# Attention over the channels and positions of 16 images: the order of two images' chains, the kinds of tiles and the place of the W row

## The diff under test

Six things. Image 1's chain is a stream of its own (`C`) on each engine, with its own columns of every small tile and other PSUM banks for its early steps, and the new plans put its first steps among the last of image 0's. The W row is no longer broadcast by TensorE from `wcol` and copied by ScalarE: GpSimd multiplies the U row by the negated group means. `ainv` is no longer multiplied into the query before the key's matmuls but after them. VectorE sums image 1's products one tile at a time, where it took two, and GpSimd makes two more of the products. 32 tiles are turned instead of 36, and the laid ones are 5 b, 18 c, 9 d instead of 10, 11, 7. The row dots write two `junk` tiles in turn. All plans are new.

```diff
 KINDS = (
-    ("aaaa", "bccd", "aaaa", "bbcd", "aaaa", "bccd", "aaaa", "bbcd"),
-    ("aaaa", "bccd", "aaaa", "bbcd", "aaaa", "bccd", "aaaa", "aaaa"),
+    ("bccc", "aaaa", "ccdd", "aaaa", "aaaa", "bbcd", "cccd", "aaaa"),
+    ("aaaa", "ccdd", "aaaa", "bbcc", "aaaa", "ccdd", "aaaa", "cccd"),
 )
-POOLED = (3, 2, 3, 2, 3, 2, 3, 2)
+POOLED = ((3, 2, 3, 2, 3, 2, 3, 2), (3, 3, 3, 2, 3, 3, 3, 2))
+
+ADDED = (2, 1)
...
 PLANS = dict(
     pe=(
-        "17L c L c L c 4L c L t 8c 2L c L c L c 2L c 2L t 2c 2t c t 2c t c 2t x 2c x b c 2t x c x b 8c b c 2b c t c t "
-        "b c 2t 2b x 2c 2t x c b 2c 2b c b 2t x 2t x b 2t x b x 3b 2t 2b 2t b x b 2t x 2t x b x 3b 2t b 2t x 2b x 2b "
-        "2t b x b x 4b"
+        "17L 2c 2L c 4L c t 8c 2L c 2L c L c 2L c 2L t 2c 2C c t c C t c x t x C t b 2t 8C x b C x 2b C 2t C 2b C t "
+        "2b 2t 2C x b C x C t b C t 2b 2t x b x b 3t b t x b x b t 2b 2t b t x b x 3t b t x 2b x 2b 3t 2b x 2b x 2b"
     ),
...
     pool=(
-        "22L c 18L c 4d c 2d 2m 3s 2d s m c 3s m s m s 5d s d s m 2s 2m 3s m 3s 2m 2s"
+        "21L c 21L 2c C 6d s 3m 3s 2m 2s C 2d s C s m d 2m s m 3s 2d m d m 2s 5d s d s 2m 2s m s m s 2m s m 2s"
     ),
 )
...
+        early = (small, square_ps[1])
...
 @block.gpsimd
-                pool.wait_ge(scored, PAIRS * (n - 2) + t // 2 + 1)
+                pool.wait_ge(scored, QUAD * (n - 2) + t + 1)
...
+            def chain(image):
...
+                pool.wait_ge(ev["row"], image + 1)
+                pool.wait_ge(ev["shift_stat"], image + 1)
+                g.tensor_tensor(rows[:, image, W_ROW, :].rearrange("p (g e) -> p g e", e=GROUP),
+                                rows[:, image, U_ROW, :].rearrange("p (g e) -> p g e", e=GROUP),
+                                shift_stat[:, image, :].unsqueeze(2).to_broadcast([P, GROUPS, GROUP]), ALU.mult
+                                ).then_inc(ev["shift_row"], 1)
...
 @block.scalar
-                    act.wait_ge(ev["row_ps"], 2 * image + 2)
-                    s.activation(rows[:, image, W_ROW, :], wide[:], ACT.Copy).then_inc(ev["row"], 1)
+                act.wait_ge(ev["y_cent"], image + 1)
+                s.activation(shift_stat[:, image, :], shift_at(image), ACT.Copy).then_inc(ev["shift_stat"], 1)
...
 @block.tensor
-                    pe.wait_ge(ev["q_inv"], image + 1)
-                    for h in range(H):
-                        last = mm(small[:, A_AT + h:A_AT + h + 1], qrow[:, h * P:(h + 1) * P], ainv[:], ...)
+                pe.wait_ge(ev["q_exp"], image + 1)
+                for h in range(H):
+                    mm(small[:, A_AT + h:A_AT + h + 1], qrow[:, h * P:(h + 1) * P], ones[0:1, 0:1], ...)
+                mm(small[:, A_AT + H:A_AT + H + 1], ones[0:1, :], asum[:], ...).then_inc(ev["a_ps"], 1)
...
-                    pe.wait_ge(ev["row"], 2 * image + 1)
-                    broad_row(wide, wcol, image).then_inc(ev["row_ps"], 1)
...
 @block.vector
-                            dve.wait_ge(multiplied, pooled + min(POOLED[q], 2 * pair + 2))
+                        step = ADDED[image]
+                        for lo in range(0, QUAD, step):
+                            dve.wait_ge(multiplied, pooled + min(POOLED[image][q], lo + step))
...
-                        if n:
-                            dve.wait_ge(row_dotted, n)
-                        v.tensor_tensor_reduce(out=junk[:], in0=xs[:, image, at, :], in1=key_row[image][:], ...)
+                        if n > 1:
+                            dve.wait_ge(row_dotted, n - 1)
+                        v.tensor_tensor_reduce(out=junk[:, n % 2, :], in0=xs[:, image, at, :], in1=key_row[image][:], ...)
```

More of the change, by code:

```diff
@@ L92 @@
 EVENTS = (
-    "sums_x", "gs", "group_ps", "neg_mean", "mean_sq", "mean_wq", "var", "rs", "rows_ps", "rows", "weighed_s", "logits",
-    "lmax", "max_ps", "max_neg", "probs", "mass_ps", "mass_inv", "means_ps", "masked", "cols", "half_rs", "y_cent",
-    "weighted_ps", "weighted", "pooled_ps", "pooled_sum", "pooled_c", "pooled", "v_ps", "v", "z_ps", "z", "z_sq", "z_var_ps",
+    "sums_x", "gs", "group_ps", "neg_mean", "mean_sq", "mean_wq", "var", "rs", "rows_ps", "weighed_s", "logits",
+    "lmax", "max_ps", "max_neg", "probs", "mass_ps", "mass_inv", "means_ps", "masked", "cols", "half_rs", "y_cent", "shift_stat",
+    "weighted_ps", "weighted", "pooled_ps", "pooled_sum", "pooled_c", "pooled", "v_ps", "v", "z_ps", "z", "z_sq",
+    "z_var_ps",
     "z_var", "z_rstd", "z_gamma", "z_beta", "z_tanh", "u", "w", "y_mean", "q_ps", "q_min", "q_exp", "q_inv", "a_ps",
-    "a", "key_ps", "key", "v_col", "wk", "wk_all", "const_ps", "key_bias", "row_ps", "row", "key_row",
+    "a", "key_ps", "key", "v_col", "wk", "wk_all", "const_ps", "key_bias", "row_ps", "row", "shift_row", "key_row",
 )
-GROUP_AT, BIAS_AT, MASS_AT, POOL_AT, ZVAR_AT, A_AT, CONST_AT, WK_AT = 0, 4, 8, 12, 20, 24, 28, 40
+GROUP_AT, BIAS_AT, MASS_AT, ZVAR_AT, A_AT, CONST_AT, WK_AT = 0, 4, 8, 20, 24, 28, 40
 ROWS_AT, MAX_AT, QUERY_AT = 44, 128, 256
@@ L154, in build @@
         bq2_row = sb("bq2_row", [1, D])
[L155 to L169, removed]
+        gs = sb("gs", [P, IMAGES, 2 * GROUPS])
+        neg_mean = sb("neg_mean", [GROUPS, IMAGES])
+        mean_sq = sb("mean_sq", [GROUPS, IMAGES])
+        group_var = sb("group_var", [GROUPS, IMAGES])
+        rs_one = sb("rs_one", [GROUPS + 1, IMAGES])
+        spread = sb("spread", [GROUPS + 1, IMAGES, GROUPS + 1])
+        picked = sb("picked", [P, IMAGES, 2 * J, PER])
+        cols = sb("cols", [P, IMAGES, 2 * J])
+        half_rs = sb("half_rs", [P, IMAGES, J])
+        logits = sb("logits", [P, IMAGES, TILES])
+        lmax = sb("lmax", [P, IMAGES])
+        neg_max = sb("neg_max", [P, IMAGES])
+        prob = sb("prob", [P, IMAGES, TILES])
+        mass = sb("mass", [P, IMAGES])
+        inv_mass = sb("inv_mass", [P, IMAGES])
         pool_c = sb("pool_c", [P, J])
@@ L188, in build @@
         asum = sb("asum", [1, 1])
[L189 to L190 removed]
+        ainv = sb("ainv", [P, 1])
+        acol = sb("acol", [P, H + 1])
         key = sb("key", [P, IMAGES, J])
@@ L243, in one_of, with mean_at, shift_at, neg_m @@
             return columns_at.rearrange("p (o r) -> p o r", r=SAME)[:, 0:blocks, 0]
+        def mean_at(image):
+            return sum_ps[image][:, 0:J]
+        def shift_at(image):
+            return sum_ps[image][:, GROUPS:2 * GROUPS]
+        def neg_m(image):
+            return cols[:, image, 0:J]
+        def rs_col(image):
+            return cols[:, image, J:2 * J]
         def shift_slot(n):
@@ L284, in _ @@
             sp.wait_ge(cleared, 1)
-            sp.dma_start(spread[GROUPS:GROUPS + 1, GROUPS:GROUPS + 1], w["ch_wq_b"].rearrange("(o d) -> o d", o=1)
-                         ).then_inc(bias_in, 16)
+            for image in range(IMAGES):
+                sp.dma_start(spread[GROUPS:GROUPS + 1, image, GROUPS:GROUPS + 1],
+                             w["ch_wq_b"].rearrange("(o d) -> o d", o=1)).then_inc(bias_in, 16)
             sp.dma_start(bq2_row[:], w["sp_wq_b"].rearrange("(o d) -> o d", o=1)).then_inc(bias_in, 16)
@@ L332, in _ @@
             pool.wait_ge(cleared, 1)
-            g.affine_select(out=spread[0:GROUPS, 0:GROUPS], in_=spread[0:GROUPS, 0:GROUPS], compare_op=ALU.not_equal,
-                            fill=1.0, base=0, pattern=[[-1, GROUPS]], channel_multiplier=1).then_inc(made, 1)
+            for image in range(IMAGES):
+                g.affine_select(out=spread[0:GROUPS, image, 0:GROUPS], in_=spread[0:GROUPS, image, 0:GROUPS],
+                                compare_op=ALU.not_equal, fill=1.0, base=0, pattern=[[-1, GROUPS]],
+                                channel_multiplier=1).then_inc(made, 1)
             g.affine_select(out=ident[:], in_=ident[:], compare_op=ALU.not_equal, fill=1.0, base=0, pattern=[[-1, P]],
@@ L347, in multiply @@
                         n = quad_no(image, q)
-                        for t in range(POOLED[q]):
+                        for t in range(POOLED[image][q]):
                             pool.wait_ge(loaded[image][q], 16)
@@ L357, in multiply @@
                             yield
[L359 to L367, removed]
+            def chain(image):
+                pool.wait_ge(ev["var"], image + 1)
+                g.tensor_tensor(rs_one[0:GROUPS, image:image + 1], group_var[:, image:image + 1], halves[0:GROUPS, :],
+                                ALU.pow).then_inc(ev["rs"], 1)
+                yield
+                pool.wait_ge(ev["z_var"], image + 1)
+                g.tensor_tensor(zrstd[:], zvar[:], halves[:], ALU.pow).then_inc(ev["z_rstd"], 1)
+                yield
+                pool.wait_ge(ev["row"], image + 1)
[4 more added lines that the diff above has]
+                                ).then_inc(ev["shift_row"], 1)
+                yield
             def direct():
                 for n, (image, q, t) in enumerate(DIRECT):
-                    pool.wait_ge(ev["row"], 2 * image + 2)
```

(71 more changed lines are left out.)

474 lines of the change are left out of this document (233 added, 241 removed), and 3 rows, old and new, of the table dve.

## What the kernel has to compute

```python
x = x + _ref(_gn(x))                                # _gn: 32 groups of 16 channels, mean and variance per image

def _ref(x, ...):                                   # b, n = h*w positions, c = 512, c2 = 256
    ch_wv = (x @ ch_wv_w + ch_wv_b)                 # b n c2
    ch_wq = softmax(x @ ch_wq_w + ch_wq_b, axis=1)  # b n 1, over the positions
    ch_wz = einsum('bnd,bno->bd', ch_wv, ch_wq) @ ch_wz_w + ch_wz_b
    channel_weight = sigmoid(layernorm(ch_wz) * ln_gamma + ln_beta)
    channel_out = channel_weight * x
    sp_wv = channel_out @ sp_wv_w + sp_wv_b
    sp_wq = softmax(mean(channel_out @ sp_wq_w + sp_wq_b, over positions), axis=-1)
    sp_wz = einsum('bd,bnd->bn', sp_wq, sp_wv)
    return sigmoid(sp_wz) * channel_out
```

## The kernel as it stood

| | before |
|---|---|
| time of three runs | 176.47 us median (174.33, 176.47, 176.92) |
| the profiled execution | 177.74 us, span of its slowest core 175.7 us |
| spans of the 8 cores | 168.6 to 175.7 us, granted clock 0.987 to 0.941 |
| busy, slowest core | PE 138.1 us (79%), DVE 133.9 (76%), POOL 113.2 (64%), ACT 106.4 (61%) |
| DMA | 18.89 MB read, 16.78 MB written |

### Profiler output for the unedited kernel

How to read it: one execution, slowest core, us unless ns; L and a number is a source line. 1 busy time by engine, 2 the same in 40 slices (tenths; PEclk the granted TensorE clock), 3 DMA queues, 4 the chain that set the end, 5 groups by cost and what they waited for, 6 DMA issues and landing times. The chain is left out here.

```text
span 175.7 us, 2927 instructions; the slowest of 8 cores (168.6 to 175.7 us)
## 1 busy us (share of the span) xinstructions
PE 138.1 (79%) x994; PEld 75.2 (43%) x994; DVE 133.9 (76%) x255; ACT 106.4 (61%) x178; POOL 113.2 (64%) x106
## 2 busy tenths in 40 slices
PE   4097766787898896699799999789886697888840
PEld 1020111142232552298645259459653674456420
DVE  4088899699998899935766869994999993873760
ACT  2526485775496170376636129699298699999410
POOL 3548999895679487005955733929999459559400
PEclk9999999999999999889855999999999699999995
DMA  3999999999999810000000008356082285586694
GB/s 101 256 304 321 321 352 343 347 338 299 331 296 330 335 43 0 0 0 0 4 0 0 0 4 330 149 231 250 2 366 112 123 354 242 239 330 269 272 379 190
DMA packets 7429, 35.86 MB, mean 204 GB/s; under 512 B 884, under 2 KB 1909, under 8 KB 3702
## 3 DMA queue, kind: packets, MB, share of 16 engines
q1 hardware_dynamic: 7414, 35.67, 56.2%
HBM read 18.89 MB, written 16.78 MB: 203 GB/s over the span
## 5 line engine op out<-in xcount | busy, mean ns | idle before, releaser
L355 POOL TENSOR_TENSOR prods<-xs,wq_all 128x512 f32<-128x512 f32 x40 | 50.0, 1285 | 15.6 <-DVE scores L770 8.4
L420 ACT ACTIVATE ring<-xs 128x1024 f32<-128x1024 f32 x32 | 32.2, 1049 | 21.9 <-DMA xs<-x 21.9
L398 POOL TENSOR_TENSOR xs<-xs,prods 128x512 f32<-128x512 f32 x21 | 28.6, 1372 | 16.2 <-DVE xs L936 11.7
L770 DVE TENSOR_REDUCE scores<-prods 128x64 f32<-128x1024 f32 x32 | 38.0, 1209 | 1.2 <-POOL prods L355 1.1
L927 DVE SCALAR_TENSOR_TENSOR xs<-bank,gate,xs 128x512 f32<-128x512 f32 x36 | 26.1, 744 | 8.4 <-ACT gate L498 4.1
L481 ACT ACTIVATE ring<-bank,wcol,ucol 128x512 f32<-128x512 f32 x36 | 26.4, 773 | 8.7 <-PE bank L695 5.4
L695 PE MATMUL bank<-ident,xs 128*128 128x128 f32 x144 | 23.8, 303 | 2.6 <-ACT ring L481 2.3
L730 PE MATMUL bank<-ident,ring 128*128 128x128 f32 x144 | 22.3, 290 | 4.5 <-DVE xs L927 4.4
L568 PE MATMUL bank<-ring,ones 128*32 128x512 f32 x128 | 18.1, 640 | 7.4 <-ACT ring L420 7.4
L907 DVE CUSTOM_DVE_ANT_0 junk<-xs,bank,wk_all 128x512 bf16<-128x512 f32 x28 | 20.8, 742 | 2.0 <-DVE tdot L907 1.7
L730 PEld LDWEIGHTS bank<-ident,ring 128*128 128x128 f32 x144 | 16.9, 148 | 11.5 <-DVE xs L927 6.6
(11 more groups left out here) (133 smaller groups left out, 162.5 us busy)
## 6 DMA issues: line engine op xcount, KB each, us to landing
xs<-x SPq DMA_DIRECT2D x15, 1024.0 KB, 20.7
out<-xs SPq DMA_DIRECT2D x14, 1024.0 KB, 4.4
out<-xs SPq DMA_DIRECT2D x8, 256.0 KB, 3.8
xs<-x SPq DMA_DIRECT2D x2, 512.0 KB, 5.7
wv<-ch_wv_w SPq DMA_DIRECT2D x1, 512.0 KB, 34.0
wz<-ch_wz_w SPq DMA_DIRECT2D x1, 512.0 KB, 31.2
wq<-sp_wq_w SPq DMA_DIRECT2D x1, 512.0 KB, 19.1
wv2t<-sp_wv_w_t SPq DMA_DIRECT2D x1, 512.0 KB, 19.2
```

What stands on the lines that cost most here:

```text
L355: g.tensor_tensor(prods[:, n % 2 * QUAD + t, :], xs[:, image, q * QUAD + t, :], wq_all[:], ALU.mult).then_inc(multiplied, 1)
L398: g.tensor_tensor(dst, dst, shift_slot(n), ALU.add).then_inc(shifted, 1)
L420: s.activation(ring[:, at:at + 2, :], xs[:, image, q * QUAD + 2 * half:q * QUAD + 2 * half + 2, :], ACT.Square).then_inc(squared, 1)
L770: v.tensor_reduce(scores[:, image, first:first + 2, 0:GROUPS], prods[:, at + 2 * pair:at + 2 * pair + 2, :].rearrange("p t (g e) -> p t g ...
```

## A guess before measuring

Neither DMA nor one engine but image 1's chain was taken to bound the kernel. GpSimd's start at 79, 80 of work, 5 of waits and about 5 for the last store gave 169 to 170; predicted 169.5 us, range 164.5 to 175.5.

## Measured

Run time went up by 1.2%.

| | before | changed |
|---|---|---|
| time, 20 runs each | 176.90 us median (174.33 to 178.29) | 178.56 us median (176.29 to 180.16) |
| ratio | | 1.0119, 95% interval 1.0066 to 1.0171: slower by 1.2% |
| the profiled execution | 177.74 us, span of the slowest core 175.7 | 177.58 us, span of the slowest core (core 3) 175.9 |
| busy, slowest core | PE 138.1, DVE 133.9, POOL 113.2, ACT 106.4 us | PE 142.9, DVE 134.8, POOL 134.9, ACT 105.8 us |

The changed kernel was also run on a second chip, where it took 180.08 us beside 178.55.

The account below looks back on a forecast made before the run.

Parts of the forecast that it names:

- The head start: Image 1's statistics, logits and weighing placed among image 0's last steps; not all of the gain was expected to reach the end.
- Image 1's chain bounds the kernel, and its `rs_one` comes 12 to 15 us earlier: Image 1's chain, running behind image 0's, holds the work; its `rs_one`, at 85.94 us before, moves 12 to 15 us earlier.
- The end of the chain comes 10 to 15 us earlier, near 112 us: Image 1's last chain step on ACT, the W row, at 122.44 us before, moves 10 to 15 us earlier, near 112.
- Image 0's W row no longer waits, and GpSimd starts its finishing work at 79 us: GpSimd, which waited 11.64 us until 80.78, makes that row itself in about 1.3 us and starts finishing at about 79.
- GpSimd's finishing work grows from 60.6 to 77.4 us: Finishing laid tiles on GpSimd: 60.6 us with 10 b, 11 c, 7 d; 77.4 with 5 b, 18 c, 9 d.
- 79 + 80 + 5 of waits + 5 for the last store make 169 to 170 us: GpSimd's start at about 79, its work of 80, waits of 5 and about 5 for the last store: 169 to 170 us.
- The other side: GpSimd becomes the bottleneck with 4 us of waits in three or four places, 181 us: GpSimd's c and d tiles wait for ACT's gains and VectorE's sums, ending at 181 us; slower was given 0.08.

## Afterwards

### Why the prediction was wrong

The prediction was 169.5 us and faster; measured were 178.56 beside 176.90 us, slower by 1.2%.

**The main cause.** The head start was nearly used up before it reached the step that matters, and the changed kernel's cores lost more clock. In both kernels, on all eight cores of the profiled executions, the end comes 56 to 59 us after image 1's U row is made, the step that its finished tiles wait for. The change brought the early statistics of that chain (`rs_one`) 11 us forward, from 85.9 to 74.8 us in the median of eight cores, but the U row came at 115.9 us where it had come at 115.0. Nor did the tail get shorter, as GpSimd was given more finishing work, which now fills it: 19.84 of 20 us between 130 and 150, 13.13 before.

At like clock something of the gain is left. The one core of the changed kernel that kept the full clock up to 150 us took 166.8 us; the six cores of before without a long fall took 168.6 to 172.4. The three with a fall to 0.50 and no 0.81 took 169.7 to 172.0 us, the two such cores of before 175.7 each. So at like clock the change is worth 2 to 6 us, by few cores. But the fall to 0.50 came to seven of eight cores, where before it came to two, and four cores had 0.81 besides and took 173.9 to 175.9. The kernel's time is that of its slowest core, and in all 31 runs of the changed kernel whose cores were read the slowest had a mean clock under 0.84. In the 22 of them taken with the result 108 of 176 cores were under 0.84 and took 175.8 us in the median, and 48 at 0.90 to 0.96 took 171.4. In 43 runs of the kernel before, on the three chips of the experiments, 3 of 344 cores were under 0.84.

Point by point:

- *Image 1's chain bounds the kernel, and its `rs_one` comes 12 to 15 us earlier.* The first half held, in a stronger form than it was meant: when matmuls added on TensorE made the U row 26.6 us late, the end came 26.5 us late. (They held up image 0's work too, so this doesn't single out the chain.) The second came out at 11 us, a little under the range.
- *The end of the chain comes 10 to 15 us earlier, near 112 us.* **This step failed.** It took a head start at the first step for one at the last. The W row came 4.3 us earlier on the slowest cores (122.44 to 118.13), as it is no longer broadcast and copied; the U row came 1.0 us earlier there (118.51 to 117.48), and 1.4 between the earliest core of before and the one that kept the full clock now (111.64 to 110.26). Two places took the rest. The first is VectorE's sums of image 1's own products, without which the softmax can't begin. They were over at 73.4 us at full clock before, 9 us ahead of `rs_one`; in the changed kernel, where they are made one tile at a time among the steps of both chains, they end at 77.5, 4 us behind it. So the weighing of the sums moved only from 83.94 to 77.61 us and the softmax's exp from 87.65 to 82.39: 9.5 us of head start became 5.3. On the slowest cores 11 us became 4.8, with TensorE at 0.65 of its clock from 72 to 84 us and busy for 12.00 of 12. The second place lies between the weighted sum and the U row, 16.1 us before and 19.4 now at full clock. There VectorE took up the chain's `pool_v` at 97.91 us, 1.8 us after TensorE had its input ready (96.11), behind two finishing steps of image 0's d tiles (3.43 us) and one of a turned tile (0.74); before it took it up at once (100.09, 100.12). The prediction looked at 72 to 78 us, where VectorE had 2 of 6 us free, asked when the loads ended and not when the sums did, and priced nothing behind that. These causes are read from the rows; no run tried them.
- *Image 0's W row no longer waits, and GpSimd starts its finishing work at 79 us.* The time is right, 77.65 us at full clock and 80.33 on the slowest core, but it is no gain: the kernel before started at 77.68 and 80.78. The W row was ready at 73.4 us, and GpSimd then waited 3.76 us for VectorE's last product sum, the same that holds the softmax.
- *GpSimd's finishing work grows from 60.6 to 77.4 us.* Right: 78.1 us.
- *79 + 80 + 5 of waits + 5 for the last store make 169 to 170 us.* At full clock the sum was nearly met: start 77.65, last instruction ended at 163.4, end 166.8. But it was set against 176.47 us, the slowest core's time, while cores of the kernel before without a long fall of the clock already took 168.6 to 172.4. **The comparison failed:** the sum had no term for the clock, though the spans of before ran from 168.6 to 175.7 us, and the slowest core of the changed kernel took 175.9.
- *The other side: GpSimd becomes the bottleneck with 4 us of waits in three or four places, 181 us.* The time came near it, by another way. GpSimd was full in the tail and not waiting. With its shift additions cut to a quarter of the columns, which takes 20 us of its work away, the tail got only 2 to 3 us shorter; with the old kinds of tiles it took 52.4 us in the median, and 56.0 with the new ones in orders made the same way. So GpSimd's load costs the tail 2 to 4 us, which is the slack that an earlier chain would have needed; the second figure comes from other orders of work and is the less certain.

**The clock.** In the changed kernel's profiled execution core 5 had 1.00 up to 150 us and took 166.8 us. Core 4 fell to 0.50, the lower of the two levels (1.2 of 2.4 GHz), for 12 us between 76 and 88 and took 171.6 (U row 115.39). Core 3 had that and 0.81 from about 50 us on, and took 175.9 (U row 117.48). Ahead of the fall (60 to 76 us) TensorE was busy for 15.42 of 16 us on core 3, 14.05 on core 4 and 13.59 on core 5, so by these rows the cores that fell were the busier ones. Core 3, at 0.81, is busier for the same work because each piece takes longer. In this execution the 0.81 came to all four cores of one die. The Trainium skill, "TensorE: Matmul & The Clock Gate", section "Seeing it yourself", tells of a peak-current limiter that takes a whole die to 13/16 of the clock when several of its cores run dense matmuls. The trace agrees in the size, 0.81, but the runs don't bear out the whole die: when the changed kernel was run again on a second chip, cores 0, 1, 4 and 5 had 0.81 between 52 and 60 us, and the other two cores of each die had 1.00. The measurement decides here.

**What stays open.** How much of the slowdown the 0.81 and the 0.50 each make by themselves. The 3 to 5 us between cores of one kernel are a comparison of cores that had it with cores that had not, not a trial. With TensorE's order of the load phase put back, only a fifth of the cores were under 0.84, and the kernel took 182.34 us beside 179.38, but with that order image 0's softmax came 2 to 4 us later as well, in the median of the cores. What in the change brings the lower clocks about wasn't parted either. With the old kinds, the old sharing of the products and the old sums of two tiles in orders made anew, none of 32 cores was under 0.84; with the changed kernel's own kinds in orders made anew in the same way it was 18 of 32, so it isn't the interleaving of the two chains alone. But TensorE's order of the load phase differs between these two as well. Nor was it tried what the changed kernel takes with VectorE's product sums ended as early as before.

### What to carry to other kernels

Find the step from which the time to the end is the same on all cores, and ask of a head start what is left of it at that step: which other input each step waits for, and which full engine it passes through; at the same time ask what fills the stretch behind it. Work given to an engine with time to spare is not free if that time lies in the tail. And compare like with like: the sum of durations from full-clock rows answers to a full-clock core, while the time is that of the slowest core, so the spread of the cores' spans belongs in the sum. One core of each kernel is no fair pair either: the core of before that suits it best was 2 us ahead of all the others.

### What the runs showed of the hardware

- Less work on TensorE made its clock lower and the kernel no faster. With three of four transposes of the turned tiles left out the mean clock went from about 0.86 to 0.76 and the time to 181.26 us, 1.0093 of the kernel before (1.0048 to 1.0138); the same edit to the kernel before gave 181.18 beside 179.34, with a mean clock of 0.80 instead of 0.93 on the same chip.
- A lowered clock of 0.81 can come to two cores of a die and leave the other two at 1.00: when the changed kernel was run again on a second chip, cores 0, 1, 4 and 5 had it between 52 and 60 us. In 14 of the 22 runs taken with the result a die had cores with a mean clock over 0.90 and cores under 0.87 at once.
- 64 matmul instructions of 128*32 weights and 512 columns took 28.8 us, 0.45 each, when all wrote the same strip of 32 output partitions, and 64 of the same size that wrote four such strips in turn took 7.07 us, 0.11 each, both at clock 1.00. The two groups differ also in operands and in that the first starts each sum anew, so that the strips are the reason is not shown apart:

```profile
83.51 7.07 PE L648 MATMUL bank<-xs,prob 128*32 128x512 f32 x64
```

- VectorE's `scalar_tensor_tensor` took 745 ns with one tensor in PSUM and 1399 ns in the mean (741 to 1759) with both in SBUF, while GpSimd was busy; page of the changed kernel:

```profile
L942 DVE SCALAR_TENSOR_TENSOR xs<-bank,gate,xs 128x512 f32<-128x512 f32 x32 | 23.2, 745 | 9.2 <-PE bank L746 6.2
...
L959 DVE SCALAR_TENSOR_TENSOR xs<-prods,gate,xs 128x512 f32<-128x512 f32 x9 | 12.4, 1399 | 0.3 <-issue 0.2
```

  The Trainium skill, "GPSIMD Engine Reference", section "1. Specifications", has GpSimd's SBUF interfaces shared with VectorE and names two SBUF inputs as a case of contention; the two rows agree. In the kernel before, with GpSimd less busy, the second form took 1139 ns, over 7 instructions. The change has 9, so this is worth 4.4 us of VectorE's time at most.
